# Reordering a tile's input, a first spread and filler products in a one-core ViT layer

## The edit

Three things change. On TensorE the last tile's `turn` goes ahead of the fourth tile's scores, and on ScalarE the copy out of it (`turned`) ahead of the third tile's `spread_a`. At the start of the rounds VectorE spreads a tile as soon as its low part is there, and not after the next tile's low part; ScalarE's `gram_out` and `turned_a` of the last tile each move one tile back. On TensorE the numbers of idle products change in the front, and new ones stand behind the rounds, with waits on `h2_read` that keep their bank free.

```diff
 # ScalarE, front
             for s in range(TILES + 1):
                 if s == 2:
                     v_out(0)
-                if s >= TILES - 1:
-                    spread_a(s - 2)
-                if s == TILES:
-                    softmax_exp(s - 1)
                 if s < TILES:
                     turned(s)
                 if s == 1:
                     wvo_out()
-                if 2 <= s < TILES - 1:
+                if s >= 2:
                     spread_a(s - 2)
+                if s == TILES:
+                    softmax_exp(s - 1)
...
 # ScalarE, start of the rounds
                 start_x(t)
-                if t == 0:
-                    gram_out(TILES - 1)
-                else:
+                if t >= 1:
                     spread_x(t - 1, t)
                 if t == 1:
+                    gram_out(TILES - 1)
+                if t == 2:
                     turned_a(TILES - 1)
...
 # VectorE, start of the rounds
                 start_x(t)
-                if t >= 1:
-                    spread_x(t - 1, t)
+                if t + 1 < TILES:
+                    spread_x(t, t + 1)
...
 # TensorE, gram(t)
-                stream((1, 1, 2, 6, 0)[t], B_TURN)
+                stream((0, 1, 3, 7, 0)[t], B_TURN)
...
 # TensorE, front
-                if s + 1 < TILES:
+                if s < TILES:
                     turn(s)
                 scores(s - 1)
                 project_v(s - 1)
-                if s + 1 == TILES:
-                    turn(s)
                 columns(s - 2)
                 gram(s - 2)
...
 # TensorE, behind the rounds
             mix_of(2)
-            stream(3, B_ATT(0))
+            stream(6, B_ATT(0))
...
             attention(0)
+            stream(2, B_ATT(1))
             turn_attention(0)
...
                 up(t)
+                if t == 0:
+                    pe.wait_ge(h2_read, 2)
+                    stream(4, B_ATT(1))
                 if t == 1:
                     attention(3)
                 if t >= 2:
                     add_halves(t - 2)
                 turn_picks(t)
+                if t + 1 < TILES:
+                    pe.wait_ge(h2_read, t + 2)
+                    stream((3, 2, 2, 2)[t], B_ATT(t + 1))
```

## What the kernel has to compute

```python
h = patches(x) @ W.T + b                       # (32, 16, 64)
# attention, per image and head:
x = layernorm(h)
xn = layernorm(x) * ln_g + ln_b                # 112 zero rows ahead
q, k, v = split(xn @ w_qkv)
attn = softmax(q @ k^T)                        # one token a landmark
z = attn^T / (max row sum * max column sum over everything)
for _ in range(6):
    az = attn @ z
    z = 0.25 * z @ (13 I - az @ (15 I - az @ (7 I - az)))
out = attn @ z @ (attn @ v) + conv(v, res_kernel)
h = h + x + out @ w_out + b_out
# experts, on y = layernorm(h):
mask = one_hot(top_k(y @ Wg + bg, 2)).sum(-2)
h = h + sum_e mask[e] * (gelu(y @ W1[e] + b1[e]) @ W2[e] + b2[e])
```

## Where the time went without the edit

| | before |
|---|---|
| time, median of 3 | 145.74 us |
| profiled execution: time / span | 145.9 us / 143.8 us |
| TensorE matmul busy | 129.7 us (90%) |
| VectorE busy | 116.6 us (81%) |
| ScalarE busy | 102.2 us (71%) |
| mean granted clock | 0.941 |

### One profiled run, no edit

How to read it: one execution, slowest core, us unless ns; L and a number is a source line. 1 busy time by engine, 2 the same in 40 slices (tenths; PEclk the granted TensorE clock), 3 DMA queues, 4 the chain that set the end, 5 groups by cost and what they waited for, 6 DMA issues and landing times.

```text
span 143.8 us, 7018 instructions
## 1 busy us (share of the span) xinstructions
PE 129.7 (90%) x2988; PEld 109.4 (76%) x2988; DVE 116.6 (81%) x314; ACT 102.2 (71%) x303; POOL 18.8 (13%) x44
## 2 busy tenths in 40 slices
PE   5898989969998899999899999999997778898883
PEld 3476756537465699999799999999995667687662
DVE  0257899997645899999999999999999897778651
ACT  1725568663755999999899999999987843533530
POOL 7347250920000000000000000000000312011000
PEclk9999999995569779999999999999999997799999
DMA  4996000000000000000000000000000000000000
GB/s 139 355 301 159 5 0 0 9 0 5 0 5 0 0 5 5 5 5 5 0 0 0 5 0 0 0 0 0 5 5 0 7 0 5 2 0 13 8 8 13
DMA packets 3363, 3.85 MB, mean 27 GB/s; under 512 B 1999, under 2 KB 2255, under 8 KB 3344
## 3 DMA queue, kind: packets, MB, share of 16 engines
q1 hardware_dynamic: 2914, 2.96, 6.9%
q10 hardware_dynamic: 430, 0.60, 1.3%
HBM read 3.43 MB, written 0.14 MB: 25 GB/s over the span
## 4 chain that ended last, share of the span: by engine, by line
DVE 42%; PE 41%; issue 6%; ACT 5%; DMA 4%; POOL 1%; SPq 1%; DVEq 0%; ACTq 0%
PE ps L1190 13%; DVE bd L269 10%; DVE qbd L269 9%; DMA x_sb<-x_l_dram 4%; DVE x L790 4%; PE ps L1089 3%; DVE q L800 3%; PE ps L1299 3%; DVE score L699 2%; PE ps L985 2%; PE ps L965 2%; PE ps L1320 2%; PE ps L1338 1%; PE ps L1175 1%; PE ps L1169 1%
## 5 line engine op out<-in xcount | busy, mean ns | idle before, releaser
L425 ACT ACTIVATE bd<-x,cst 119x272 f16<-119x272 f16 (+1 forms) x63 | 30.6, 532 | 0.7 <-DVE x L790 0.5
L269 DVE TENSOR_TENSOR bd<-x,blocks 119x1360 f16<-119x1360 f16 (+1 forms) x35 | 29.5, 842 | 0.1
L1190 PE MATMUL ps<-q,qbd 119*128 119x34 f16 (+1 forms) x960 | 29.2, 178 | 0.4 <-issue 0.4
L1190 PE MATMUL ps<-x,bd 119*128 119x34 f16 (+1 forms) x960 | 27.8, 180 | 0.5 <-DVE bd L269 0.5
L1190 PEld LDWEIGHTS ps<-x,bd 119*128 119x128 f16 (+1 forms) x960 | 27.2, 97 | 1.0 <-DVE bd L269 1.0
L1190 PEld LDWEIGHTS ps<-q,qbd 119*128 119x128 f16 (+1 forms) x960 | 27.6, 96 | 0.5 <-issue 0.5
L425 ACT ACTIVATE qbd<-q,cst 119x272 f16<-119x272 f16 (+1 forms) x54 | 26.4, 535 | 0.1
L269 DVE TENSOR_TENSOR qbd<-q,blocks 119x1360 f16<-119x1360 f16 (+1 forms) x30 | 25.1, 840 | 0.0
L366 POOL TENSOR_TENSOR rstd<-powarg,exponent 119x1 f32<-119x1 f32 (+1 forms) x5 | 3.8, 755 | 97.9 <-DVE powarg L876 97.9
L1175 PE MATMUL ps<-units,times 119*128 119x170 f16 (+1 forms) x60 | 14.2, 237 | 0.3 <-DVE x L790 0.3
L1169 PE MATMUL ps<-x,times 119*128 119x136 f16 (+1 forms) x70 | 10.2, 229 | 0.0
(11 more groups left out here) (146 smaller groups left out, 259.1 us busy)
## 6 DMA issues: line engine op xcount, KB each, us to landing
x_sb<-x_l_dram SPq DMA_DIRECT2D x4, 357.0 KB, 6.2
p<-p_dram SPq DMA_DIRECT2D x1, 320.0 KB, 7.0
cst<-cst_dram ACTq DMA_DIRECT2D x1, 303.5 KB, 3.9
p<-p_dram SPq DMA_DIRECT2D x1, 262.0 KB
p<-p_dram ACTq DMA_DIRECT2D x2, 128.5 KB, 6.1
p<-p_dram SPq DMA_DIRECT2D x1, 256.0 KB, 5.8
x_sb<-x_l_dram SPq DMA_DIRECT2D x1, 204.0 KB, 7.3
p<-p_dram SPq DMA_DIRECT2D x1, 192.0 KB, 2.7
```

Of the source, the lines that this page charges most:

```text
L269: return engine_tt(dst[r, t, :, :, 0:n * ROWS].rearrange("p s h (g c) -> p (s h) g c", c=ROWS), src[r, t].rearrange("p s h c -> p (s h) c" ...
L425: last = nc.scalar.activation(dst[r, t, :, :, ROWS * g:ROWS * g + ROWS].rearrange("p s h c -> p (s h) c"), src[r, t].rearrange("p s h c -> ...
L1190: last = mm(out, spread_parts[r, t, i, k, :], parts[r, t, :, k, :], start=False, stop=(k == HEADS - 1 and i + j == 2))
```

## On the chip

Run time went down by 2.7%.

The changed kernel takes 142.66 us (median of 6 runs, 141.64 to 143.04); the kernel before, run beside it on that chip, 147.17 us (6 runs, 145.71 to 148.36). The ratio is 0.973, with a 95% interval of 0.966 to 0.980. The ratios here and their intervals leave out executions over 1.5% above the same kernel's fastest, and many of those are ones with a low clock, while medians and ranges hold all.

The account below looks back on a forecast made before the run. The prediction took one chain through TensorE, from the last tile's turn to the scale, to bound the kernel where the change acts first. 145.7 - 3.0 (front) - 0.4 (behind the rounds) = 142.3 us, range 140.9 to 144.6.

Parts of the forecast that it names:

- Behind the rounds: After the rounds, idle products in pauses may hold the clock, saving 0.9 us and delaying real work 0.5 us: 0.4 us net.
- The front: From the last tile's turn to the scale: earlier input and a held clock bring the last column sums about 3 us sooner.
- the third gram would start 1.0 us sooner: In the front, the third gram starts when its spread ends, as ScalarE copies the last tile's input about 1.5 us earlier.
- The second claim: In the front, TensorE waits 0.99 us for the last tile's input; right there the clock falls from 0.96 to 0.50.
- The start of the rounds: At the first square: VectorE's spread comes 0.7 us sooner, but the last gram's copy moves behind ScalarE's spread; nothing counted.
- The strongest way to the other side: In the front the clock falls anyway; only 1.0 us is left, new products cost 0.5 us: 145.2 us; no separate chance.

Follow-up runs that it names:

- the pause filled: Kernel before in its old order, with five idle products in TensorE's 0.99 us pause ahead of the last tile's input: median 143.81 us beside 145.41 us, ratio 0.991.

## Afterwards

### Why the prediction was right, and which of its steps were not

The forecast was 142.3 us, faster by over 2%; 142.66 us was measured, with a ratio of 0.973. The main cause of the gain is that the changed kernel runs TensorE less often at half clock, and the idle products bring this without the new orders. Its twelve executions had mean granted clocks of 0.964 to 0.988; of the later 45 of the kernel before, 27 were under 0.95, and with all idle products in the old orders one of twelve. At one clock there is little left to tell: at 0.976 the kernel before took 142.14, 142.33, 143.03 and 143.55 us, the changed one 141.91, 142.01 and 142.90 us. With all idle products and the old orders the kernel took 142.96 us, with the whole change 142.79 us, and before 146.97 us, on one chip.

How the gain divides between the front's idle products and those behind the rounds isn't settled. Those behind the rounds alone gave 142.78 us beside 145.41 us for the kernel before (ratio 0.990, 0.983 to 0.997), the front's new numbers alone 144.16 us beside 146.34 us (0.980, 0.971 to 0.989), on another chip and beside seven executions. The size isn't either: the repeat of the whole change had a ratio of 0.990 (0.979 to 1.000), so that "over 2%" rests on the medians and on the first comparison.

That the sum came out is in part luck. It put 3.0 us on the front and 0.4 us behind the rounds. The whole of the front's change alone gave 143.86 us beside 145.41 us, with a ratio of 1.002, so no gain that can be told from noise; what stands behind the rounds gave 2.6 us in the medians.

**Behind the rounds: right in kind, too small.** The prediction said 0.9 us saved by the clock and 0.5 us lost to products that stand in the way, 0.4 us net. In the profiles the stretch from the first copy of picks to the first result fell from 10.32 to 8.70 us, 1.62 us, and nothing was lost. With a full clock and none of the new idle products the same stretch took 8.84 us (the kernel with only the front's numbers changed), so the products cost nothing there: they fill pauses that end on other engines. All five profiles with these products show a clock of 1.00 from 112 us to the last product. Of the five without them, four show a low stretch after 111 us, of 3.4 to 13.6 us each, and with only the front changed one cost 5.2 us (14.07 against 8.84 us).

**The front: 3.0 us forecast, 2.7 us at the scale, but for another reason.** Two claims stood behind the term. The first, that the third gram would start 1.0 us sooner once the last tile's input is turned early, held only where the clock did. In the changed profile the gram started at 32.58 us in place of 32.38, for a low clock at 22 to 26 us had already made everything later: 19.8 us behind the first score reduction, as with all idle products in the old orders. In the three profiles of the new order whose clock held up to there it came 18.5 us behind it, before 19.3 us: 0.8 us sooner, a part of which is the clock's, since the two idle products just ahead of it took 0.80 us before and three took 0.66 us at full clock. The moved transpose still waited 0.68 us for another tile's copy. The second claim, that the clock falls because TensorE waits there 0.99 us, is the step that failed. With that pause taken away by the order alone the clock fell all the same, at 29.5 us, and the front from the first score reduction to the scale took 32.9 us; in a kernel whose front was untouched it fell at 28 to 29 us, ahead of the pause. A pause can pass without a fall too: in the kernel with the front's part alone TensorE was busy for only 0.32 us from 29 to 30 us and the clock stayed at 1.00. What stands is the price of a low clock on a chain that TensorE carries: the six idle products ahead of the fourth gram took 2.10 us at 0.50 with the new order alone, the seven of the changed kernel 1.31 us at 1.00. The table tells it by where the clock was low:

| low clock in the front | order old | order new |
|---|---|---|
| from 28-32 us to 42-43 us | 32.3, 32.8 us | 32.9 us |
| at 22-27 us only | 29.7, 29.9, 30.1 us | 29.8 us |
| none | not profiled | 28.6, 28.6, 28.6 us |

Along the first two rows the order makes no difference that can be read; down a column the clock makes 2.2 to 4.3 us. What the order is worth where the clock holds isn't shown for the front. Over the whole kernel it can't be much: one execution with all idle products in the old orders had a mean clock of 1.00 and a span of 139.1 us, and the shortest span of the changed kernel is 138.7 us, at 0.984. The weak side of the reading was one trace: a fall right behind a pause looked like its effect, and a second trace of the same program showed it elsewhere.

Why the late dip came in all three profiles with the front's old numbers (and no filler), and in none of the six with the new ones, isn't settled. Up to 29.5 us the kernel with the new order alone differs from the one with the whole front's part by one idle product, ahead of the first gram; and in three of the six, and with the pause filled, a dip at 22 to 27 us had come first. It may be the numbers, or it may be chance.

**The start of the rounds: right that nothing is gained.** The prediction counted nothing. The distance from the scale to the first square grew from 2.85 to 3.23 us, because the last tile's copy now waits on ScalarE behind a spread, and was 2.85 us again with this part put back. From the scale to the first attention product the changed kernel took 65.65 us and then 64.86 us, and the kernels with the old start 65.07 to 65.73 us (but for the one whose clock fell in the middle): no difference that can be told from the clock's.

**The range and the other side.** The strongest way to the other side, that the clock falls anyway, is what the order alone showed in its profile: 148.31 us, and 144.29 us in the median (146.34 us before). The kernel before ranges from 142.1 to 154.5 us over its 51 timed executions, wider than the range of the forecast, which spoke of no such spread. The sum in the profiles is 2.70 at the scale, less 0.35 up to the first attention product, plus 1.64 behind it: 3.99 us, as the last result shows.

The Trainium skill ("TensorE: Matmul & The Clock Gate", Part 1) says of the slow products at a kernel's start that their number differs between runs, because the monitor behind the clock runs free of the kernel. No run here has a slow start, for the clock is 1.00 up to 22 us in all ten profiles, but in the middle the traces show a difference of the same kind: programs with the same front show the fall at 31.7 and at 28 to 29 us. The Trainium skill says in the same place that for modelling the ramp at the start is worth less than 1% of a typical span. A low stretch in the middle is worth more here: the one behind the rounds cost 5.2 us of 145, over 3%.

### What to carry to other kernels

Where TensorE hands over to other engines in short turns, look at the granted clock of each stretch before its instruction times, and take at least two profiles before tying a fall to the pause beside it. Idle products in pauses that end on another engine are cheap (here 8.70 us with them, 8.84 without, at full clock), and their worth is fewer executions with a long low stretch, so read the mean granted clock of every execution and judge them by medians and spread and not by the best run. A reordering that shortens a chain on paper should be priced at the same clock on both sides; here the one in the front was worth at most 0.8 us at one step, and nothing of the whole time that could be measured beside the idle products.

### What the runs showed of the hardware that was not expected

- One program's executions spread by 7 to 9% on one core: 142.33 to 152.84 us and 142.14 to 154.47 us for the kernel before. A low clock goes with a part of it: on the second of these chips the four shortest executions had mean clocks of 0.964 to 0.988, the longest 0.887. Another part has another cause, which stays open: two executions at 0.965 took 148.32 and 149.88 us, where two at 0.964 took 143.40 and 143.92 us, and the two of 153 us with idle products alone had 0.998 and 0.999.
- The clock fell to half with TensorE hardly idle: in the kernel with idle products behind the rounds alone it was busy for 2.00 of 2.00 us from 26 to 28 us and 0.73 of the next 1.00 us in which it fell. With the front's part alone no fall followed a microsecond in which it was busy for only 0.32 us.
- The clock was once low inside the rounds too, 0.57 over 68 to 72 us, after TensorE had been busy for 3.31 of 4.00 us.
- The first score reduction came at 12.5 to 13.8 us in nine profiles and at 16.4 us in one; a later start moved the whole span.
